# The adapter's 12 hidden units, computed with tokens on the partitions

## The edit

The units are computed the other way round: the turned tokens are the loaded weights, and W1 the moving operand of 12 columns, so 128 tokens lie on the partitions and 2 x 12 units along them. DVE adds b1 (now a row that is repeated on all partitions) out of PSUM and sets a 13th column to 1; ACT takes the exponential from SBUF; DVE makes its three passes over 2 x 12 elements. The new step "turn" brings the units back with two transposes, and ACT copies the 13 rows into hid_g, where the 13th row now carries the bias. Some setup on GpSimd (POOL) goes. In INTERLEAVE one letter is added for each image; by it "turn" comes directly behind "hid" of the same image, and "adapt" keeps its place 2 to 9 steps of other images later.

```diff
-    CHAIN += [("stats", LN_L1, 1), ("ln", LN_L1, 1), ("hid", 0, 1), ("adapt", 0, 1)] if _l == 0 else []
+    CHAIN += [("stats", LN_L1, 1), ("ln", LN_L1, 1), ("hid", 0, 1), ("turn", 0, 1), ("adapt", 0, 1)] if _l == 0 else []
...
-        hid, hid_e = part(HID, 0, N), part(HID, N, N)
+        hid, hid_e = part(P, 0, NT, HID + 1), part(P, N, NT, HID)
...
# TensorE
-                    for kt, rows_ in enumerate((P, TAIL)):
-                        last = mm(tile(uses[0])[0:HID, 0:N], ad_w1_all[0:rows_, kt, :], xt[u][0:rows_, kt, :],
-                                  start=kt == 0, stop=kt == 1)
+                    for t in range(NT):
+                        for kt, rows_ in enumerate((P, TAIL)):
+                            last = mm(tile(uses[0])[:, t * HID:(t + 1) * HID], xt[u][0:rows_, kt, t * P:(t + 1) * P],
+                                      ad_w1_all[0:rows_, kt, :], start=kt == 0, stop=kt == 1)
+                    last.then_inc(full[uses[0][0]], 1)
+                if stage == "turn":
+                    pe.wait_ge(hid_step, (NTH[stage, k, u] + 1) * 3)
+                    for count in inputs(uses[0]):
+                        pe.wait_ge(*count)
+                    for t in range(NT):
+                        last = nc.tensor.transpose(tile(uses[0])[0:HID + 1, t * P:(t + 1) * P], hid[u][:, t, :], ident)
                     last.then_inc(full[uses[0][0]], 1)
                 if stage == "adapt":
-                    pe.wait_ge(hid_step, (NTH["hid", 0, u] + 1) * 3)
-                    for count in inputs(uses[0]):
+                    for count in inputs(uses[0], USES["turn", 0, u, 0][0]):
                         pe.wait_ge(*count)
...
# ScalarE
                 if stage == "hid":
-                    have(act, "ad_b1")
-                    act.wait_ge(setup_late, 2)
+                    act.wait_ge(*read(uses[0]))
+                    nc.scalar.activation(hid_e[u], hid[u][:, :, 0:HID], ACT.Exp, scale=-1.702).then_inc(hid_exp, 1)
+                if stage == "turn":
+                    act.wait_ge(setup_zero, 2)
+                    if u >= HID_RING:
+                        act.wait_ge(*filled(USES["adapt", 0, u - HID_RING, 0][0]))
                     act.wait_ge(*filled(uses[0]))
-                    out = tile(uses[0])[0:HID, 0:N]
-                    nc.scalar.activation(hid[u][:, :], out, ACT.Identity, bias=p_("ad_b1", HID))
-                    nc.scalar.activation(hid_e[u][:, :], out, ACT.Exp, bias=hid_nb[:, :], scale=-1.702)\
-                      .then_inc(taken[uses[0][0]], 1)
+                    nc.scalar.copy(hid_g[u][0:HID + 1, :], tile(uses[0])[0:HID + 1, 0:N]).then_inc(taken[uses[0][0]], 1)
...
# VectorE
                 if stage == "hid":
+                    have(dve, "ad_b1")
+                    dve.wait_ge(*filled(uses[0]))
+                    vec.memset(hid[u][:, :, HID:HID + 1], 1.0)
+                    vec.tensor_tensor(hid[u][:, :, 0:HID], tile(uses[0])[:, 0:NT * HID].rearrange("p (t n) -> p t n", t=NT),
+                                      b_over(p_("ad_b1"), NT), ALU.add).then_inc(taken[uses[0][0]], 1)
+                if stage == "turn":
 
                     nth = NTH[stage, k, u]
-                    dve.wait_ge(*read(uses[0]))
-                    vec.tensor_scalar(hid_e[u][:, :], hid_e[u][:, :], 1.0, None, ALU.add).then_inc(hid_step, 1)
+                    dve.wait_ge(hid_exp, NTH["hid", k, u] + 1)
+                    vec.tensor_scalar(hid_e[u], hid_e[u], 1.0, None, ALU.add).then_inc(hid_step, 1)
                     dve.wait_ge(hid_step, nth * 3 + 1)
-                    vec.reciprocal(hid_e[u][:, :], hid_e[u][:, :]).then_inc(hid_step, 1)
+                    vec.reciprocal(hid_e[u], hid_e[u]).then_inc(hid_step, 1)
                     dve.wait_ge(hid_step, nth * 3 + 2)
-                    if u >= HID_RING:
-                        dve.wait_ge(*filled(USES["adapt", 0, u - HID_RING, 0][0]))
-                    vec.tensor_tensor(hid_g[u][0:HID, :], hid[u][:, :], hid_e[u][:, :], ALU.mult).then_inc(hid_step, 1)
+                    vec.tensor_tensor(hid[u][:, :, 0:HID], hid[u][:, :, 0:HID], hid_e[u], ALU.mult).then_inc(hid_step, 1)
```

More of the change, by code:

```diff
@@ L90 @@
 HID = 12
-HID_ONE = 32
 WM = HW // 2 + 1
@@ L109 @@
     (None, [("w_proj0", 2 * C), ("w_fc1_0", 2 * F)]),
-    (None, [("b_fc2_0", C), ("w_fc2_0", FM * C), ("ad_w1", 2 * HID), ("ad_b1", 1), ("ad_w2", C)]),
+    (None, [("b_fc2_0", C), ("w_fc2_0", FM * C), ("ad_w1", 2 * HID), ("ad_b1", HID), ("ad_w2", C)]),
     (None, [("w_qkv1", 2 * 3 * C), ("b_proj1", C)]),
@@ L160 @@
     "aaaaAbcbacabdcadbbBbacabcccdaaaaaaabaCbdcaaaaaacbbbbdbbaabaaccbadaacbabbadbbbcaDadcbbbadcbcabddbbabddbcd"
-    "bbacccacbcadbbcdabcdccbccaccdacdddcbaddccbadddcadaabdbcdddcdbccddbcdbabacdaccabdcaaddbbacaaadcbbbaabdaac"
-    "baaddacabbbdacbcaccbccdacbbddbbaccbbccbccbacbbdccacabdddcbcdbcddbdaccddadddddddaddbcdadbddccdbcddcdcdcdb"
-    "dcad"
+    "bbacccacbcadbbcdaabcdccbccaccdacdddcbaddccbbadddcadaabdbcdddcdbccddbcdbabaccdaccabdcaaddbbacaaadcbbbaabd"
+    "daacbaaddacabbbdacbcaccbccdacbbddbbaccbbccbccbacbbdccacabdddcbcdbcddbdaccddadddddddaddbcdadbddccdbcddcdc"
+    "dcdbdcad"
 )
@@ L196, in psum_uses @@
         kinds = {"ln": "s", "qk": "b", "v": "b", "rel": "bb", "rel_rows": "b", "top": "b", "top_rows": "s",
-                 "mix": "s", "proj": "b", "fc1": "b", "fc2": "b", "hid": "s", "adapt": "b", "dft": "b",
+                 "mix": "s", "proj": "b", "fc1": "b", "fc2": "b", "hid": "s", "turn": "s", "adapt": "b", "dft": "b",
                  "mix1": "b", "mix2": "b", "idft": "b"}.get(stage, "")
@@ L271, in program @@
         hid_g = [sb(f"hid_g{r}", [P, N]) for r in range(HID_RING)] * (B // HID_RING)
-        hid_nb = sb("hid_nb", [HID, 1])
         qk_bias = sb("qk_bias", [P, 2, QKM])
@@ L374, in program @@
         hid_step = sem("hid_step")
+        hid_exp = sem("hid_exp")
         z_step = sem("z_step")
@@ L849, in _ @@
                 if stage == "mix2":
-                    pe.wait_ge(setup_late, 3)
+                    pe.wait_ge(setup_late, 1)
                     for count in inputs(uses[0], USES["mix1", 0, u, 0][0]):
@@ L1237, in _ @@
                       .then_inc(biased[u], 1)
[L1238 to L1249, removed]
                 if (stage, k, u) == ("ln", LN_L2A, 0):
@@ L1253, in _ @@
                     pool.wait_ge(rstd_ready, NTH["stats", k, u] + 1)
-                    pool.wait_ge(setup_late, 2)
                     gp.tensor_scalar(fw2[FS:P, :, 0, :], fw2[FS:P, :, 0, :], -1.0, None, ALU.mult).then_inc(setup_late, 1)
-                    pool.wait_ge(setup_late, 3)
+                    pool.wait_ge(setup_late, 1)
                 if (stage, k, u) == ("ln", LN_L2M, 0):
@@ L1395 @@
     put("ad_w1", every, split_rows(a["L1_conv_W1"]))
-    put("ad_b1", slice(0, HID), a["L1_conv_b1"])
+    put("ad_b1", every, np.broadcast_to(a["L1_conv_b1"], (P, HID)))
     put("ad_w2", slice(0, HID), a["L1_conv_W2"])
-    put("ad_w2", slice(HID_ONE, HID_ONE + 1), a["L1_conv_b2"])
+    put("ad_w2", slice(HID, HID + 1), a["L1_conv_b2"])
     forward, back = dft_tables()
```

## The computation

```
def _L1_conv_ref(x, W1, b1, W2, b2, gamma, beta):     # x: 4 x 16 x 16 x 192, W1: 192 x 12, W2: 12 x 192
    out1 = _layernorm(x, gamma, beta)
    hid = out1 @ W1 + b1
    hid = hid * jax.nn.sigmoid(1.702 * hid)
    out = hid @ W2 + b2
    return x + out
```

## Baseline

| | |
|---|---|
| median of 3 runs | 326.68 us (322.55 to 327.4) |
| profiled execution | 322.93 us, span 320.9 us |
| TensorE (PE) busy | 291.6 us, 91% of the span |
| VectorE (DVE) busy | 182.5 us, 57% |
| ScalarE (ACT) busy | 139.9 us, 44% |
| mean granted TensorE clock | 0.989 of full speed |

### One profiled run, no edit

The page is one execution under the profiler, slowest core; times in us unless marked ns, Lnnn a source line. Parts: engine busy times, 40 slices in busy tenths (PEclk is TensorE's granted clock), DMA queues, the critical chain, the costliest instruction groups (busy, mean ns, idle before and its releaser), DMA issues.

```text
span 320.9 us, 6440 instructions
## 1 busy us (share of the span) xinstructions
PE 291.6 (91%) x2492; PEld 219.7 (68%) x2492; DVE 182.5 (57%) x455; ACT 139.9 (44%) x255; POOL 50.5 (16%) x107
## 2 busy tenths in 40 slices
PE   1699979999999999999997695979999999999996
PEld 0467566866876877767694493557566796878995
DVE  3511449586586563859449878949755623542043
ACT  2346312721544366374415518542575309462220
POOL 2308180030020120211222110020102001030000
PEclk9999997999999999999999999979999999999999
DMA  7834985975160300016605634410550000000002
GB/s 260 142 134 98 203 220 95 266 202 114 17 166 0 126 0 2 4 22 205 183 13 140 161 113 134 122 45 3 149 147 2 0 4 3 0 2 2 0 27 74
DMA packets 19201, 28.89 MB, mean 90 GB/s; under 512 B 3520, under 2 KB 14788, under 8 KB 19172
## 3 DMA queue, kind: packets, MB, share of 16 engines
q1 hardware_dynamic: 16772, 24.95, 30.5%
q10 hardware_dynamic: 1568, 2.84, 2.6%
q0 software_dynamic: 832, 0.70, 1.1%
HBM read 17.18 MB, written 8.21 MB: 79 GB/s over the span
## 4 chain that ended last, share of the span: by engine, by line
PE 77%; DMA 7%; ACT 6%; issue 4%; DVE 3%; ACTq 1%; SPq 1%; POOL 0%; DVEq 0%; POOLq 0%
PE big L809 10%; PE big L646 10%; PE big L649 6%; PE big L598 6%; PE one L635 6%; PE big L688 4%; PE big L793 3%; PE big L698 3%; PE big L612 3%; PE big L596 3%; DMA qs<-area 3%; PE big L868 3%; PE big L610 2%; ACT probs L948 2%; PE one L661 2%
## 5 line engine op out<-in xcount | busy, mean ns | idle before, releaser
L1109 DVE TENSOR_REDUCE top<-big 98x4 f32<-98x784 f32 (+1 forms) x48 | 50.4, 1093 | 19.5 <-PE big L612 14.7
L948 ACT ACTIVATE probs<-big 98x784 f32<-98x784 f32 (+1 forms) x48 | 42.3, 922 | 29.6 <-PE big L598 18.8
L646 PE MATMUL big<-area,par 128*128 128x256 f32 (+1 forms) x160 | 38.1, 379 | 2.2 <-ACT area L886 1.3
L1223 POOL TENSOR_TENSOR var<-mv,eps 128x2 f32<-128x2 f32 x20 | 3.9, 194 | 202.2 <-DVE mv L1019 202.2
L646 PEld LDWEIGHTS big<-area,par 128*128 128x128 f32 x160 | 28.3, 197 | 9.6 <-issue 6.4
L809 PE MATMUL big<-par,area 128*128 128x192 f32 x192 | 33.0, 328 | 0.3 <-issue 0.2
L809 PEld LDWEIGHTS big<-par,area 128*128 128x128 f32 x192 | 31.1, 190 | 1.4 <-issue 1.3
L1177 DVE TENSOR_TENSOR x<-big,x 128x384 f32<-128x384 f32 x20 | 11.1, 554 | 34.8 <-PE big L809 25.8
L969 ACT ACTIVATE area<-big,par 128x256 f32<-128x256 f32 x48 | 18.9, 476 | 16.9 <-PE big L649 16.7
L635 PE MATMUL one<-probs,v 98*32 98x196 f32 (+1 forms) x384 | 23.3, 360 | 0.9 <-DMA area<-area 0.6
L897 ACT ACTIVATE area<-big,qk_bias,par 128x256 f32<-128x256 f32 x24 | 11.8, 561 | 27.4 <-PE big L649 27.4
(11 more groups left out here) (123 smaller groups left out, 451.6 us busy)
## 6 DMA issues: line engine op xcount, KB each, us to landing
rel_scratch<-area ACTq DMA_DIRECT2D x4, 660.0 KB, 6.4
qs<-q_parts SPq DMA_DIRECT2D x4, 576.0 KB, 4.7
par<-packed SPq DMA_DIRECT2D x2, 960.0 KB, 5.9
k_side<-table SPq DMA_DIRECT2D x6, 288.0 KB, 6.5
ks<-k_main SPq DMA_DIRECT2D x4, 384.0 KB, 5.6
q_side<-rel_turned SPq DMA_DIRECT2D x16, 84.0 KB
q_parts<-qk_part SPq DMA_DIRECT2D x4, 288.0 KB, 2.8
par<-packed SPq DMA_DIRECT2D x1, 962.0 KB, 5.0
```

The lines of the kernel that those rows point to most:

```text
L646: mm(out, lhsT[:, 0, :], rhs[:, 0, :], start=i < 2, stop=False, skip_group_check=True)
L948: nc.scalar.activation(probs[nth % 2][0:rows, kt, :, 0:cols], tile(uses[0])[0:rows, :].rearrange("p (j n) -> p j n", j=GH)[:, :, 0:cols], ...
L1109: vec.tensor_reduce(into, src, AX.X, ALU.max, negate=True).then_inc(taken[uses[0][0]], 1)
```

## A guess before measuring

The prediction took TensorE to set the pace: stops 8.4 plus work 1.6, less 0.9 old wait and some 4 caught up, about +5 us on 326.7, so 331.5 us, between 326 and 337.

## Measured

The kernel now needs 5.1% more time.

The changed kernel takes 341.51 us (median of 4 runs, 339.15 to 344.23) against 326.12 us (4 runs, 322.55 to 327.4). The ratio is 1.051, with a 95% interval of 1.038 to 1.064: slower by 15.4 us at the medians. In a second set of runs the ratio was 1.053 [1.043, 1.063]. Ratios leave out runs that took over 1.5% longer than the fastest of the same kernel, so they can differ from the ratio of two medians; this matters for the kernel with filled stops, where two of four runs, the profiled one among them, are left out.

A forecast was written before the change was run, and what follows sets the result against it.

The forecast's parts named there:

- TensorE sets the pace and takes its steps strictly in the listed order: Where the change acts: the chain that ended last runs over TensorE for 77% of the span.
- stops of 3 us in image a and 2.4 in d: At turn, directly behind hid: TensorE idle until DVE's passes end, going on near 126.8 in a, transposes near 205.7 in d.
- images b and c stop for 1.5 us each: At turn in images b and c: TensorE taken to stand still 1.5 us in each.
- the shorter passes bring little: DVE's reciprocal, 7.0 us in all, shrinks to passes over 24 elements; nearly all of this lies beside TensorE.
- TensorE's own added work is 1.6 us: Eight short products replace four, plus transposes: 0.3 to 0.5 us more per image, 1.6 us in the sum.
- ACT and DVE catch up some 4 us while TensorE stands: During the stops at turn: some 4 us subtracted from the loss, marked as a guess.
- the old wait of the product with W2: The step needing the units' result cost TensorE 0.9 us in one image before; subtracted as saved.
- the sum: Stops 8.4, TensorE work 1.6, less 0.9 old wait, less some 4 caught up: about +5 us on 326.7.

The follow-up runs named there:

- the kernel with filled stops: Changed kernel with 8, 5, 9 and 7 dummy products for images a to d ahead of TensorE's wait in turn; 338.3 us, ratio 1.032.

## Afterwards

### Why the prediction was wrong

The main cause of the measured loss, 326.12 to 341.51 us, is the place of the new step: "turn" comes directly behind "hid" in TensorE's order, so TensorE stands idle for 10.0 us (2.89, 1.63, 3.11 and 2.39 us in the four images) until DVE and ACT have made the units. TensorE's clock falls at three of these four places, and its busy time from there to the end is 6.9 us longer. With every instruction kept but the transposes freed from this wait (they read the identity, so the units' product is left out of the output), the kernel took 325.67 us, ratio 1.012 [0.997, 1.026]. With "turn" only moved later in the order, it took 331.3 us.

- That TensorE sets the pace and takes its steps strictly in the listed order, so that the new step stops it: right. The forecast named stops of 3 us in image a and 2.4 in d; the trace has 2.89 and 2.39, by the chain that was foreseen. Even with the old layout, "adapt" put directly behind "hid" cost 17.9 us of stops and 353.58 us in all.
- That images b and c stop for 1.5 us each, a figure taken without being worked out: near for b (1.63), by luck, and half of what c took (3.11). In c DVE had two maxima of 1.2 us each and an addition in its queue ahead of the adapter's bias; the forecast had not followed DVE's queue there. The four stops came to 10.0 us and not 8.4.
- That the shorter passes bring little, as they lie beside TensorE: right. The reciprocal fell from 1.74 to 0.30 us an image, 5.8 us in all, and only the 0.9 us came back that the product with W2 had waited for the units before. The Trainium skill states on its page "VectorE: DVE Perf Modes", section "Why `tensor_reduce` can't reduce along partition axis", that the partition lanes are independent pipelines and the data streams along the free dimension. The trace agrees: 24 elements on 128 partitions took about a sixth of the time of 256 elements on 12, though there are as many of them.
- That TensorE's own added work is 1.6 us, 0.3 to 0.5 for each image: of the right order at most. With the wait taken out, the stretch from one "hid" to the next was 0.2 us longer than before for each of the images a and b; for c and d the traces do not part it from other differences.
- That ACT and DVE catch up some 4 us while TensorE stands, marked as a guess: this is the first step that failed. From "hid" of the first image to the end, TensorE's idle time outside the four stops fell by only 1.5 us, and 0.9 of that is the old wait of the product with W2, which the sum had counted by itself. So some 0.6 us were caught up in place of 4.
- That the time behind a stop is the same as before: the forecast had no term for TensorE's clock, and this is the second step that failed, and the larger. Behind the stops of images a, c and d the granted clock was 0.50 to 0.60 in stretches in which TensorE was busy nearly throughout; 24 records of the second MLP product took 5.58 us in place of 4.14, the first MLP product 4.58 in place of 3.06, and the values' product 3.45 in place of 1.89, 4.5 us for these three alone. Behind the stop of 1.63 us in b the clock stayed at its upper level, and from this "hid" to the next it took 1.7 us longer than in the kernel without the wait, hardly more than the stop. With the wait taken out, as many records kept TensorE busy for 7.6 us less, at a clock of 1.00 in place of 0.95. When TensorE was kept at work in the stops by dummy products, the first and the last of the three steps took 3.90 and 1.89 us, though it waited for the same chain; the ratio fell from 1.053 to 1.032, with two of the four runs as long as without the dummies. In image c the clock fell even so, and what brings it down there stays open.

The Trainium skill, "TensorE: Matmul & The Clock Gate", section "HAM oscillation — how this bites in real kernels", tells of a kernel in which TensorE waits for a DMA between bursts of products, so long that its clock drops; the next burst then starts at the lower level, and this is paid at every such wait. The trace agrees for the first stop: the 24 records behind it took 1.4 us longer, and 3.90 us in all, with no loss, when the stop was filled.

From "hid" of the first image to the end, the measured terms are 10.0 us for the stops, 6.9 us more of busy time and 1.5 us less of idle time elsewhere. Their sum, 15.4 us, is also the difference of the medians; where the forecast came to +5, it was short by 1.6 us in the stops, by some 3.4 in the guess and by 5.3 in TensorE's busy time, which it had at 1.6.

### What to carry to other kernels

A step that hands work from TensorE to other engines and takes it back needs other work of TensorE between the two halves, in the order of issue; when a chain of handoffs is cut in two, each half needs such a place of its own, and the queues of DVE and ACT at that place count as much as the passes themselves. When the order is merged from several chains, put a new step where its input will be ready, not next to its producer. An idle TensorE costs more than the idle time: count the work behind a stop of some 2.4 to 3.1 us, as here, at up to twice its time until the granted clock is back. The length of the stop alone does not tell: a stop of 1.63 us in the changed kernel left the clock at its upper level, while with "turn" moved later one of 1.42 us was followed by 0.50 and one of 2.47 us was not.

### What the runs showed of the hardware that was not expected

- That the clock would be lower behind three of the four stops: behind the stop in image d the granted clock was 0.50 from 220.4 to 228 us, while PE was busy for 7.4 of these 7.6 us.
- Adding 29 dummy products in TensorE's waits made the kernel faster, ratio 1.032 [1.019, 1.044] in place of 1.053 [1.043, 1.063], though only in two of four runs.
- At one place, directly behind "hid" of image c, the clock fell to 0.50 in some kernels with no stop of "turn" there (filled with dummy products, or "turn" moved later) and stayed at 1.00 in others (before, or with the wait taken out).
- The stretch ahead of the change is not repeatable: hid of image a began at 126.06 and 124.77 us in two profiles of the changed kernel, at 122.64 (before), 124.72 (turn later), 128.31 (dummy products), 123.31 (old layout, adapt at once) and 123.44 (no wait). Of the 18.9 us between the spans of the first two profiles, 3.4 lie there; no run shows that the change has a part in them.
